# A two-layer mixture-of-experts kernel: tiles in turn, an early finish of the first set, sets of four and four, and new planner data

## The chip, the cores and the metric

One Trainium2 chip, one core. The metric is the device time of one execution in microseconds. The kernel before took 1249.2, 1253.52 and 1255.35 us in three runs (median 1253.52).

## The reference

The input x has 8 batches of 1024 rows with 128 features, float32. There are two layers. In each, xn = layernorm(x), s is a sequence mixer, g is the silu of a mixture of experts, and x becomes x + s * g.

Layer 0: the mixer is linear attention with 16 heads plus an MLP 128-512-128. The expert part is a layernorm, a gelu branch, a router that picks the top 2 of 8 experts, each expert 128-256-128 with gelu, three rotations by matrix exponentials, and a sigmoid gate between the branches.

Layer 1: the mixer is a linear recurrence (32 complex states) with an MLP 128-512-128. The expert part is the top 2 of 8 gated experts plus the mean of two shared ones:

```
h = silu(x @ w1 + b1) * (x @ w2 + b2)        # 128 -> 256, per expert
routed = sum over the 2 chosen e of weight_e * (h_e @ w3_e + b3_e)
shared = mean over 2 shared experts of the same
x = x + mixer(xn) * silu(shared + routed)
```

## The kernel before, in words

Every row goes to two experts. In each layer the batches form **sets** (`SETS`, L34). When all batches of a set are routed, GpSimd has scattered their rows, sorted by expert, into a DRAM buffer `xs[q]` (L1016, steps RP and RQ, 16 scatters per batch). A set is then worked off in **tiles**: a tile is a run of 512 rows ("full") or 256 rows ("half") that belong to one expert. With n pairs in a set there are `NFULL = (n/256 - 8)/2` full and 15 half tiles, so that any split over the experts fits. Sets 0 and 1 are batches 0 to 3 and 4 to 7 in layer 0; sets 2 and 3 are batches 0 to 4 and 5 to 7 in layer 1. `TILES` (L47) lists all tiles, for each set first the full and then the half ones; a tile's number u is `BASE[q] + t`. Set 2 has 16 full and 15 half tiles, set 3 has 8 full and 15 half ones; all in all there are 108 tiles, 48 of them full.

One tile is: SP loads the rows (`LX`, `xg<-xs`, L900) and the expert's weights (`LW`, `ew<-wall`, L916), each into one of three buffers; TensorE transposes the rows (`X0`/`X1`, L1444), multiplies up (`E0u`/`E1u`; L1453 in layer 0, L1256 to L1258 in layer 1) and down (`E0d`/`E1d`, L1266); ScalarE (L1666, L1675) and VectorE (L2194, L2208) work on the intermediate values, VectorE adds the bias into `yo` (L2220 in layer 0, L2225 in layer 1), and GpSimd scatters the rows of `yo` to `ys[q]` in DRAM (L1239; 4 scatters for a full tile, 2 for a half one). `yo` has two buffers, so the add of tile u waits until the scatters of tile u - 2 have landed.

Beside the tiles runs the dense work: in layer 1 the recurrence (BU, FO, Y), its MLP (U1, D1) and the shared experts (SU, SD; their sum goes to DRAM, step SS). L3(b), the layernorm of layer 1, reuses a buffer that D1(b - 3) has to have read. The combination of layer 0 (steps YL, CA to CX) reads `ys` back once a set's tiles are done.

**The finish of a batch in layer 1**: `YF` (SP, L1001 and L1002) loads the two routed rows per token into `yy` and the shared part into `ain`; `FS` scales and adds on ScalarE (L1745) and VectorE (L2347, L2351); `FU` takes the silu (ScalarE, L1751), multiplies by the mixer and adds the residual (VectorE, L2357, L2358); `OU` (L1005) stores the batch. Two buffer pairs take turns, even batches in `yy`, `ain`, `zr`, odd ones in `yy2`, `ain2`, `zr2`. The second pair lies in memory that the dense work uses until its end, and YF(0), the first in the queue, waits for the last dense product D1(7,1) and for all shared outputs.

**What sets the order**: nothing is ordered by hand. `chains()` lists the steps of each part of the work, `needs()` says what each waits for, `WORK` and `HALF` give each step's cost on each engine in us, and `schedule()` simulates the five engines and picks, among the steps that could start soonest, the one with the highest priority: length of the tail of dependent work plus the part's constant in `PULL`. The result is a fixed order for each engine's queue (`ORDERS`) and the PSUM bank of each product. All queues are in order: what waits at the head holds all behind it.

Of the kernel before, what the change touches and what calls it, by code (L numbers as in the profile page):

```python
# [33 lines left out]
SETS = [[0, 1, 2, 3], [4, 5, 6, 7], [0, 1, 2, 3, 4], [5, 6, 7]]  # L34
# [12 lines left out]
TILES = [(q, t) for q in range(NQ) for t in range(NTILE[q])]  # L47
BASE = [TILES.index((q, 0)) for q in range(NQ)]
# [41 lines left out]
def banks_of(s, i):  # L90
# [4 lines left out]
    if s == "E0d" and rows_of(*i) == CH:  # L95
# [21 lines left out]
HALF = {"X0": "PE .31 ACT .45 DVE .25", "E0u": "PE 1 ACT .9", "E0d": "PE 1.05 DVE .45 POOL 2.4",  # L117
        "X1": "PE .31 ACT .36 DVE .7", "E1u": "PE 1.6 ACT .9 DVE .9", "E1d": "PE 1.05 DVE .4 POOL 2.4"}
# [5 lines left out]
def work(s, i):  # L124
# [4 lines left out]
    if s in HALF and rows_of(*i) == CH:  # L129
# [8 lines left out]
PULL = {"start": 26.57, "rows": 4120.92, "late": 245.6, "rest": -1202.64, "norm": -866.48, "route": 1948.18,  # L138
        "prep": 3277.3, "split": -356.49, "att": 11, "mlp": 121.03, "lambda": -1707.88, "gamma": -3742.77,
        "again": -2058.28, "dot": -403.86, "spill": -470.96, "tails": 643.25, "tables": -685.36, "weights": -2069.71,  # L140
        "lx": -3228.11, "lw": -1204.92, "x": -14.51, "up": 2111.68, "down": 359.08, "load1": -606.21, "yl": 364.95,
        "comb": -1822.2, "turn": -1158.17, "rank": 35.27, "lru": -7.64, "mlp1": 11.91, "shared": 3083.39,
        "yf": 648.99, "fin": -1519.92, "out": 3150.16}
# [3 lines left out]
def chains():  # L147
# [8 lines left out]
    for b in every:  # L156
# [9 lines left out]
        fin += [("FS", (b,))] + ([("FU", (b - 1,))] if b else [])  # L166
# [14 lines left out]
def needs(s, i, e):  # L181
# [128 lines left out]
    elif on == ("YL", "SP"):  # L310
        out = [(("WL", (0,)), "SP"), (("E0d", (h, NTILE[h] - 1)), "POOL")] + ([(("CS", (b - 1,)), "DVE")] if b else [])
# [49 lines left out]
    elif on == ("SD", "PE"):  # L361
        out = [(("SU", i + (k,)), "DVE") for k in range(4)]
    elif on == ("SD", "DVE") and b:
        out = [(("SS", (b - 1, c)), "SP")]
    elif on == ("SS", "SP"):
        out = [(("SD", i), "DVE")]
    elif on == ("YF", "SP"):
        out = [(("E1d", (h1, NTILE[h1] - 1)), "POOL")] + ([(("FS", (b - 2,)), "DVE")] if b >= 2 else [])
        out += [(("D1", (B - 1, 1)), "DVE"), (("SS", (B - 1, 0)), "SP"), (("SS", (B - 1, 1)), "SP")]
    elif s == "FS":  # L370
        out = [(("YF", i), "SP")] + ([(("FU", (b - 2,)), "DVE")] if b >= 2 and e == "DVE" else [])
    elif on == ("OU", "SP"):
        out = [(("FU", i), "DVE")]
# [65 lines left out]
def schedule(steps, waiting, line, tail):  # L439
# [17 lines left out]
    for _ in range(len(steps)):  # L457
# [21 lines left out]
        if e == "SP":  # L479
            free[e] = at + (1.0 if s in ("LX", "LW") else 0.1)  # L480
            dma = max(dma, at + 0.1) + us
            end = dma + 2.0
        else:
# [3 lines left out]
            free[e] = at + us  # L487
# [133 lines left out]
def fused_kernel(nc, x, wpack, wdown, mats, vecs, rows, gates, ebias, gens, consts, fill_in, steps, out):  # L621
    with ExitStack() as ctx:
# [210 lines left out]
        def _(sp):  # L833
# [56 lines left out]
            def load_rows(q, t):  # L890
                u = BASE[q] + t
                if t == 0:
# [10 lines left out]
            def load_weights(q, t):  # L903

                u, layer = BASE[q] + t, q // NSETS
# [12 lines left out]
            for s, i in ORDERS["SP"]:  # L918
# [70 lines left out]
                elif s == "YF":  # L989
# [1433 lines left out]
```

## Time and profile before

| | us |
|---|---|
| median of three runs | 1253.52 |
| the profiled execution: time | 1250.35 |
| its span | 1248.2 |
| TensorE busy, share | 1027.7, 82% |
| VectorE | 818.7, 66% |
| ScalarE | 687.9, 55% |
| GpSimd | 634.5, 51% |
| mean granted TensorE clock | 0.915 |

Busy is the time in which an instruction of the engine ran; the clock is the share of full speed that TensorE was granted. The page's strip of 40 slices of 31.2 us:

```profile
PE   5769678797988987889789999888999999899640
DVE  6999899534964641578484788876454757454566
PEclk9799789799888998999899998889999999999775
GB/s 321 176 79 59 96 170 170 122 128 130 130 114 90 88 86 232 209 203 119 149 100 54 107 77 95 196 54 179 232 166 126 126 153 165 234 159 231 343 190 235
```

Each digit is the busy share of a slice in tenths. TensorE is least busy at the two ends. The chain of work that ended last gives 29% of the span to TensorE, 12% to VectorE, 8% to DMA and 6% to GpSimd.

### The profile page before, as it was taken

To read this page: it belongs to the slowest core of one execution; us is meant where nothing else is said; L and a number is where in the kernel's file an instruction comes from. 1 tells how busy PE (TensorE), PEld (TensorE's weight loads), DVE (VectorE), ACT (ScalarE), POOL (GpSimd) and SP (SyncE) were. 2 spreads that over 40 slices of the span, in tenths; PEclk is the share of its full clock that TensorE was granted. 3 is DMA by queue.
4 is the path that set the end of the run, shared out by engine and by line. 5 is a ranking of instruction groups with operands and counts; after the bars stand their busy time and mean duration, and the time that the engine had idled before them with its cause. 6 is when DMAs were issued, how large, how long until landed. Compare 5 with 4: busy or idle time off the path is not lost.

```text
span 1248.2 us, 21654 instructions
## 1 busy us (share of the span) xinstructions
PE 1027.7 (82%) x6457; PEld 892.5 (71%) x6457; DVE 818.7 (66%) x2614; ACT 687.9 (55%) x1308; POOL 634.5 (51%) x811
## 2 busy tenths in 40 slices
PE   5769678797988987889789999888999999899640
PEld 5668567685877876567678888677888898788630
DVE  6999899534964641578484788876454757454566
ACT  5452836764434674678686667453644555434443
POOL 0553707777777734665634623405666446555230
PEclk9799789799888998999899998889999999999775
DMA  9821256444443337664431322515754455757957
GB/s 321 176 79 59 96 170 170 122 128 130 130 114 90 88 86 232 209 203 119 149 100 54 107 77 95 196 54 179 232 166 126 126 153 165 234 159 231 343 190 235
DMA packets 114460, 190.16 MB, mean 152 GB/s; under 512 B 18009, under 2 KB 75369, under 8 KB 113641
## 3 DMA queue, kind: packets, MB, share of 16 engines
q1 hardware_dynamic: 96168, 151.18, 40.6%
q0 software_dynamic: 18176, 37.60, 8.6%
q8 instruction: 53, 0.87, 0.3%
q14 instruction: 63, 0.51, 0.1%
HBM read 130.93 MB, written 68.40 MB: 160 GB/s over the span
## 4 chain that ended last, share of the span: by engine, by line
PE 29%; DVE 12%; DMA 8%; POOL 6%; issue 5%; ACT 2%; SPq 1%; DVEq 0%; POOLq 0%; ACTq 0%
PE bank L1266 12%; PE bank L1256 4%; PE bank L1257 4%; PE bank L1258 4%; POOL xs L1016 4%; DMA ew<-wall 3%; DMA ys<-yo,yidx 2%; POOL ys L1239 2%; DVE zr L2257 2%; PE bank L1453 1%; DVE zr L2347 1%; PE bank L1497 1%; DVE hid L2329 1%; PE bank L1444 1%; DMA xg<-xs 1%
## 5 line engine op out<-in xcount | busy, mean ns | idle before, releaser
L1239 POOL DMA_INDIRECT ys<-yo,yidx x312 | 303.3, 972 | 326.9 <-DVE yo L2225 154.0
L1016 POOL DMA_INDIRECT xs<-zp,sli x256 | 257.3, 1005 | 235.7 <-DVE sli L1829 160.7
L1266 PEld LDWEIGHTS bank<-ew,hid 128*128 128x128 f32 x1248 | 158.5, 201 | 26.8 <-ACT hid L1666 14.5
L1266 PE MATMUL bank<-ew,hid 128*128 128x129 f32 (+1 forms) x1248 | 164.3, 285 | 15.7 <-ACT hid L1666 10.4
L1266 PE MATMUL bank<-lf,hid 128*128 128x128 f32 x1024 | 128.6, 287 | 3.6 <-DVE hid L2329 2.9
L1266 PEld LDWEIGHTS bank<-lf,hid 128*128 128x128 f32 x1024 | 125.6, 203 | 7.5 <-issue 4.4
L1675 ACT ACTIVATE hid<-bank,ew 128x256 f32<-128x256 f32 (+1 forms) x108 | 59.1, 568 | 99.4 <-PE bank L1258 79.9
L2220 DVE TENSOR_TENSOR yo<-bank,ew 128x258 f32<-128x258 f32 x78 | 31.6, 423 | 107.9 <-PE bank L1266 59.3
L1256 PE MATMUL bank<-xhi,ew 128*128 128x256 f32 (+1 forms) x216 | 79.1, 366 | 23.8 <-DVE hid L2208 14.8
L1453 PE MATMUL bank<-xt,ew 128*128 128x256 f32 (+1 forms) x216 | 80.1, 504 | 14.5 <-DVE pause L2234 7.0
L1256 PE MATMUL bank<-thi,wr 128*128 128x512 f32 x160 | 75.9, 474 | 5.8 <-DVE hid L2329 4.8
L2208 DVE SCALAR_TENSOR_TENSOR hid<-bank,ew,hid 128x256 f32<-128x256 f32 (+1 forms) x108 | 61.4, 597 | 25.6 <-ACT hid L1675 23.6
L2225 DVE TENSOR_TENSOR yo<-bank,ew 128x256 f32<-128x256 f32 (+1 forms) x54 | 29.3, 543 | 72.1 <-PE bank L1266 61.8
L1257 PE MATMUL bank<-xlo,ew 128*128 128x256 f32 (+1 forms) x216 | 74.1, 343 | 0.0
L1258 PE MATMUL bank<-xhi,ew 128*128 128x256 f32 (+1 forms) x216 | 74.1, 343 | 0.0
L1666 ACT ACTIVATE hid<-bank,ew 128x256 f32<-128x256 f32 (+1 forms) x108 | 55.1, 565 | 26.5 <-issue 15.3
L1266 PE MATMUL bank<-m0d,hid 128*128 128x128 f32 x512 | 62.4, 282 | 5.9 <-ACT hid L1640 5.8
L1256 PEld LDWEIGHTS bank<-xhi,ew 128*128 128x128 f32 x216 | 43.0, 199 | 33.7 <-DVE hid L2208 16.1
L1453 PEld LDWEIGHTS bank<-xt,ew 128*128 128x128 f32 x216 | 40.4, 202 | 36.5 <-issue 25.1
L1266 PEld LDWEIGHTS bank<-m0d,hid 128*128 128x128 f32 x512 | 60.5, 197 | 8.4 <-issue 8.3
L1444 PE MATMUL bank<-con,xg 128*128 128x128 f32 x312 | 51.9, 292 | 16.3 <-DVE yo L2220 6.2
L1257 PE MATMUL bank<-tlo,wr 128*128 128x512 f32 x160 | 64.2, 401 | 0.0
(369 smaller groups left out, 2438.5 us busy)
## 6 DMA issues: line engine op xcount, KB each, us to landing
ew<-wall SPq DMA_DIRECT2D x54, 706.0 KB
ew<-wall SPq DMA_DIRECT2D x54, 322.5 KB
xg<-xs SPq DMA_DIRECT2D x48, 260.0 KB, 3.4
yy<-ys SPq DMA_DIRECT2D x8, 1032.0 KB, 5.8
yy<-ys SPq DMA_DIRECT2D x8, 1024.0 KB, 6.5
xg<-xs SPq DMA_DIRECT2D x60, 130.0 KB, 3.1
ys<-yo,yidx POOLq DMA_INDIRECT x312
xs<-sel_in SPq DMA_DIRECT2D x32, 130.0 KB, 3.0
```

Of the source, the lines that this page charges most:

```text
L1016: g.indirect_dma_start(xs[SET_OF[layer][b]], bass.IndirectOffsetOnAxis(ap=sli[:, c, t:t + 1], axis=0), zp[:, n % ZR, k, :], None).then_inc ...
L1239: g.indirect_dma_start(ys[q], bass.IndirectOffsetOnAxis(ap=yidx[:, u % 4, j:j + 1], axis=0), yo[:, u % 2, j, 0:w], None).then_inc(ysd[u % ...
L1256: mm(bank, wh, xh, start=start, stop=False)
L1257: mm(bank, wh, xl, start=False, stop=False)
L1258: return mm(bank, wl, xh, start=False, stop=stop)
L1266: ins = mm(bank[:, o * n:(o + 1) * n], hid[:, h, j * P:(j + 1) * P], w(k), start=(k == 0), stop=(k == len(slots) - 1))
L1444: ins = tr(bank[:, j * P:(j + 1) * P], xg[:, u % XR, j, 0:P], ident)
L1453: fill(s, i, mm(take(s, i, k)[:, 0:n], blk(up, k), x0, start=True, stop=True), k)
L1666: a_(hid[:, hidden_slot(s, i, k), 0:n], bank[:, 0:n], ACT.Gelu, bias=ew[:, u % ER, o + k:o + k + 1])\
L1675: a_(hid[:, hidden_slot(s, i, k), 0:n], bank[:, 0:n], ACT.Silu, bias=ew[:, u % ER, o + k:o + k + 1])\
L2208: v.scalar_tensor_tensor(out=h, in0=bank[:, 0:n], scalar=ew[:, u % ER, o:o + 1], in1=h, op0=ALU.add, op1=ALU.mult).then_inc(empty, 1)
L2220: v.tensor_tensor(yo[:, u % 2, 2 * j:2 * j + 2, :], bank[:, 0:2 * YW].rearrange("p (q n) -> p q n", n=YW), row, ALU.add).then_inc(empty, 1)
```

## The change

1. Layer 1 has sets of four and four batches; each set of the kernel then has 12 full and 15 half tiles, the total is 108 and 48 full as before.
2. Within a set full and half tiles take turns (full 0, half 0, full 1, half 1, ..., and the last three half ones). `NUMBER` gives a tile's place; buffers, queues and semaphores go by it.
3. `END_BUFFER` gives each batch its finish buffer, its place there and the batch before it in that buffer. Batches 0 to 3, 5 and 7 use the first pair, 4 and 6 the second. YF(0) waits for the end of layer 0's combination (`f_ready`), a batch of the first set for its own shared outputs; only batch 4, the first in the second pair, waits for D1(7,1) and all shared outputs.
4. `WORK`, `HALF` and the DMA latency in `schedule()` get other numbers, `OVERLAP` shortens the time that a step holds its engine there, and `PULL` has other constants. All queue orders of both layers may differ.
5. A tile's scatters also wait for `idx_ready`.

```
-SETS = [[0, 1, 2, 3], [4, 5, 6, 7], [0, 1, 2, 3, 4], [5, 6, 7]]
+SETS = [[0, 1, 2, 3], [4, 5, 6, 7], [0, 1, 2, 3], [4, 5, 6, 7]]
-TILES = [(q, t) for q in range(NQ) for t in range(NTILE[q])]
-BASE = [TILES.index((q, 0)) for q in range(NQ)]
+TILES = [(q, t) for q in range(NQ) for t in sorted(range(NTILE[q]), key=lambda t: (t, 0) if t < NFULL[q] else (t - NFULL[q], 1))]
+NUMBER = {i: u for u, i in enumerate(TILES)}
+BASE = [min(u for (p, _), u in NUMBER.items() if p == q) for q in range(NQ)]
+LAST = [[t for p, t in TILES if p == q][-1] for q in range(NQ)]
+END_BUFFER = {}
+for _b in range(B):
+    _k = int(SET_OF[1][_b] == NQ - 1 and (_b - SETS[-1][0]) % 2 == 0)
+    _before = [b for b in END_BUFFER if END_BUFFER[b][0] == _k]
+    END_BUFFER[_b] = _k, len(_before), _before[-1] if _before else None
...
-        fin += [("FS", (b,))] + ([("FU", (b - 1,))] if b else [])
+        done = [s for s, _ in fin].count("FU")
+        fin += [("FU", (k,)) for k in range(done, END_BUFFER[b][2] + 1 if END_BUFFER[b][1] else done)] + [("FS", (b,))]
+        done = [s for s, _ in fin].count("FU")
+        fin += [("FU", (k,)) for k in range(done, b)]
...
             free[e] = at + (1.0 if s in ("LX", "LW") else 0.1)
-            dma = max(dma, at + 0.1) + us
-            end = dma + 2.0
+            dma = max(dma, at + 0.6) + us
+            end = dma + 1.8
...
-            free[e] = at + us
+            free[e] = at + us - OVERLAP[e]
...
-                    if b == 0:
-                        for c in range(NC):
-                            sp.wait_ge(sh_out[c], 16 * B)
+                    k, n, before = END_BUFFER[b]
+                    if n == 0 and k == 0:
+                        sp.wait_ge(f_ready, B)
+                    elif n == 0:
                         read_out(sp, "D1", (B - 1, 1))
-                    if b >= 2:
-                        sp.wait_ge(fy_ready, b - 1)
-                    yt, at = ((yy[:, :, 0:2 * P], ain), (yy2[:], ain2))[b % 2]
+                    for c in range(NC):
+                        sp.wait_ge(sh_out[c], 16 * (B if k and n == 0 else b + 1))
+                    if n:
+                        sp.wait_ge(fy_ready, before + 1)
+                    yt, at = ((yy[:, :, 0:2 * P], ain), (yy2[:], ain2))[k]
...
                     read_out(pool, s, i, len(banks_of(s, i)) - 1)
+                    pool.wait_ge(idx_ready, u + 1)
```

## Rows read from the trace of the kernel before

**Rows 1.** Stretches: length, busy us by engine, clock, DMA share, GB/s.

```profile
900.00:950.00 50.00, 49.92 (x330) 44.63 (x329) 24.69 (x51) 22.69 (x38) 28.86 (x31) 1.00 0.48 149
...
1050.00:1100.00 50.00, 46.49 (x299) 40.30 (x298) 25.47 (x49) 21.46 (x33) 25.26 (x28) 1.00 0.63 191
...
1150.00:1200.00 50.00, 30.48 (x203) 27.74 (x201) 30.35 (x78) 25.57 (x64) 15.64 (x16) 0.82 0.94 317
```

**Rows 2.** The same table for three stretches of the end.

```profile
1062.00:1157.00 95.00, 88.58 (x603) 79.21 (x604) 45.76 (x93) 41.48 (x67) 50.38 (x53) 1.00 0.65 209
...
1157.00:1213.00 56.00, 31.28 (x186) 28.57 (x184) 34.52 (x83) 26.74 (x70) 15.48 (x16) 0.76 0.83 280
...
1213.00:1248.00 35.00, 0.00 (x0) 0.00 (x0) 25.61 (x47) 11.23 (x28) 2.24 (x3) 0.55 0.68 216
```

**Rows 3.** TensorE's waits, 1157 to 1213: us in total, times, longest.

```profile
PE bank L1256 <- DVE hid L2208: 11.8, 2, 8.3
PE bank L1256 <- DMA ew<-wall: 4.4, 3, 1.7
PE bank L1266 <- DVE hid L2208: 4.3, 3, 1.4
```

**Rows 4.** VectorE's timeline, 1191 to 1204: start, us, operation.

```profile
1191.38 2.18 DVE L2347 SCALAR_TENSOR_TENSOR zr<-yy,w,ain 128x128 f32<-128x128 f32 x8
1193.59 1.23 DVE L2351 TENSOR_TENSOR zr<-zr,yy 128x1024 f32<-128x1024 f32 x1
1194.73 1.22 DVE L2357 TENSOR_TENSOR zr<-zr,res 128x1024 f32<-128x1024 f32 x1
1195.99 1.23 DVE L2358 TENSOR_TENSOR xz<-xz,zr 128x1024 f32<-128x1024 f32 x1
...
1203.08 0.87 DVE L2208 SCALAR_TENSOR_TENSOR hid<-bank,ew,hid 128x256 f32<-128x256 f32 x2
```

**Rows 5.** SP's timeline: the first loads of the finish, and of the last set.

```profile
1157.09 0.39 SPq L1001 DMA_DIRECT2D yy<-ys  x1
...
1217.24 0.37 SPq L1001 DMA_DIRECT2D yy<-ys  x1
```

**Rows 6.** GpSimd's timeline: the last route scatter, the last scatter of tile outputs.

```profile
1059.14 0.96 POOL L1016 DMA_INDIRECT xs<-zp,sli  x1 [0.30 <-issue]
...
1214.90 1.00 POOL L1239 DMA_INDIRECT ys<-yo,yidx  x1 [0.30 <-issue]
```

**Rows 7.** DMA issues: count, KB each, median us to landing.

```profile
ew<-wall SPq DMA_DIRECT2D x54, 706.0 KB
...
yy<-ys SPq DMA_DIRECT2D x8, 1024.0 KB, 6.5
...
ain<-shd SPq DMA_DIRECT2D x8, 512.0 KB, 7.6
```

**Rows 8.** Stretches: full tiles alone, and the dense stretch before.

```profile
849.00:936.00 87.00, 85.58 (x526) 74.17 (x525) 43.68 (x74) 41.16 (x62) 57.20 (x60) 0.99 0.63 204
750.00:850.00 100.00, 84.79 (x443) 70.86 (x442) 82.96 (x281) 55.77 (x106) 27.49 (x28) 0.85 0.33 110
```

**Rows 9.** TensorE's timeline: first and last operation of one half tile.

```profile
1137.07 0.38 PE L1444 MATMUL bank<-con,xg 128*128 128x128 f32 x2
...
1138.67 1.05 PE L1266 MATMUL bank<-ew,hid 128*128 128x128 f32 x8
```

**Rows 10.** ScalarE's timeline: the first scaling of the last set.

```profile
1224.15 2.44 ACT L1745 ACTIVATE yy<-yy,w 128x128 f32<-128x128 f32 x8 [12.12 <-DMA ain<-shd]
```

**Rows 11.** GpSimd's timeline: end of batch 3's scatter, first tile output of layer 1.

```profile
763.30 0.96 POOL L1016 DMA_INDIRECT xs<-zp,sli  x1 [0.30 <-issue]
...
848.75 0.95 POOL L1239 DMA_INDIRECT ys<-yo,yidx  x1 [47.34 <-DVE yo L2225]
```

**Rows 12.** TensorE's waits, 850 to 1157.

```profile
PE bank L1256 <- DMA ew<-wall: 4.3, 7, 1.2
```

**Rows 13.** Line L2220 in full: idle before it, us and times.

```profile
  DMA ys<-yo,yidx: 42.0, 9
```

More of the change, by code:

```diff
@@ L136 @@
 ENGINES = ("PE", "DVE", "ACT", "POOL", "SP")
[L138 to L143, printed above, removed]
+PULL = {"start": -2703.1, "rows": 1399.92, "late": -2603.19, "rest": -2136.41, "norm": -2219.42, "route": 841.15,
+        "prep": 2319.18, "split": -277.07, "att": -52.16, "mlp": 1965, "lambda": -4239.01, "gamma": -431.42,
+        "again": -695.95, "dot": -2440.36, "spill": 2496.71, "tails": -1606.94, "tables": 123.42,
+        "weights": -9209.48, "lx": -4038.92, "lw": -313.49, "x": -34.16, "up": 4668.83, "down": 3382.12,
+        "load1": -4698.48, "yl": -2402.91, "comb": -3691.36, "turn": -1731.29, "rank": -23.28, "lru": 50.77,
+        "mlp1": 2047.53, "shared": 2377.76, "yf": 7525.51, "fin": 2816.14, "out": 3114.54}
+OVERLAP = {"PE": 0.2, "DVE": 0.09, "ACT": 0.11, "POOL": 0.0}
 LINKS = []
@@ L310, in needs @@
     elif on == ("YL", "SP"):
-        out = [(("WL", (0,)), "SP"), (("E0d", (h, NTILE[h] - 1)), "POOL")] + ([(("CS", (b - 1,)), "DVE")] if b else [])
+        out = [(("WL", (0,)), "SP"), (("E0d", (h, LAST[h])), "POOL")] + ([(("CS", (b - 1,)), "DVE")] if b else [])
     elif on == ("CA", "DVE"):
@@ L367, in needs @@
     elif on == ("YF", "SP"):
-        out = [(("E1d", (h1, NTILE[h1] - 1)), "POOL")] + ([(("FS", (b - 2,)), "DVE")] if b >= 2 else [])
-        out += [(("D1", (B - 1, 1)), "DVE"), (("SS", (B - 1, 0)), "SP"), (("SS", (B - 1, 1)), "SP")]
+        out = [(("E1d", (h1, LAST[h1])), "POOL")] + ([(("FS", (END_BUFFER[b][2],)), "DVE")] if END_BUFFER[b][1] else [])
+        last = B - 1 if END_BUFFER[b][:2] == (1, 0) else b
+        out += [(("CS", (B - 1,)), "DVE"), (("D1", (last, 1)), "DVE"), (("SS", (last, 0)), "SP"), (("SS", (last, 1)), "SP")]
     elif s == "FS":
-        out = [(("YF", i), "SP")] + ([(("FU", (b - 2,)), "DVE")] if b >= 2 and e == "DVE" else [])
+        out = [(("YF", i), "SP"), (("CX", (B - 1,)), "DVE"), (("LS", i), "DVE")]
+        out += [(("FU", (END_BUFFER[b][2],)), "DVE")] if END_BUFFER[b][1] and e == "DVE" else []
+    elif on == ("FU", "DVE"):
+        out = [(("D1", (b, 1)), "DVE"), (("L3", i), "ACT")]
     elif on == ("OU", "SP"):
@@ L890, in load_rows @@
             def load_rows(q, t):
-                u = BASE[q] + t
-                if t == 0:
+                u = NUMBER[q, t]
+                if u == BASE[q]:
                     sp.wait_ge(x_fill[q], 16 * (E + 1))
@@ L903, in load_weights @@
             def load_weights(q, t):
-                u, layer = BASE[q] + t, q // NSETS
+                u, layer = NUMBER[q, t], q // NSETS
                 if u == 0:
@@ L993, in _ @@
                         outputs_done(sp, q)
-                    if b == 0:
-                        for c in range(NC):
-                            sp.wait_ge(sh_out[c], 16 * B)
+                    k, n, before = END_BUFFER[b]
+                    if n == 0 and k == 0:
+                        sp.wait_ge(f_ready, B)
+                    elif n == 0:
                         read_out(sp, "D1", (B - 1, 1))
-                    if b >= 2:
-                        sp.wait_ge(fy_ready, b - 1)
-                    yt, at = ((yy[:, :, 0:2 * P], ain), (yy2[:], ain2))[b % 2]
-                    sp.dma_start(yt, yv[q][b - SETS[q][0]]).then_inc(yy_in[b % 2], 16)
-                    sp.dma_start(flat(at[:]), shd[b]).then_inc(yy_in[b % 2], 16)
+                    for c in range(NC):
[3 more added lines that the diff above has]
+                    yt, at = ((yy[:, :, 0:2 * P], ain), (yy2[:], ain2))[k]
+                    sp.dma_start(yt, yv[q][b - SETS[q][0]]).then_inc(yy_in[k], 16)
+                    sp.dma_start(flat(at[:]), shd[b]).then_inc(yy_in[k], 16)
                 elif s == "OU":
@@ L1446, in _ @@
                 elif s == "E0u":
-                    u = BASE[i[0]] + i[1]
+                    u = NUMBER[i]
                     pe.wait_ge(ew_in[u % ER], 16 * (u // ER + 1))
@@ L1454, in _ @@
                 elif s == "E0d":
-                    u = BASE[i[0]] + i[1]
+                    u = NUMBER[i]
                     down_in = ew[:, u % ER, W0UP:W0UP + 2 * YW]
@@ L1463, in _ @@
                 elif s == "E1u":
-                    u = BASE[i[0]] + i[1]
+                    u = NUMBER[i]
                     pe.wait_ge(ew_in[u % ER], 16 * (u // ER + 1))
@@ L1474, in _ @@
                 elif s == "E1d":
-                    u = BASE[i[0]] + i[1]
+                    u = NUMBER[i]
                     down_in = ew[:, u % ER, W1UP:W1UP + 2 * P]
@@ L1649, in _ @@
                 elif s in ("X0", "X1"):
-                    u = BASE[i[0]] + i[1]
+                    u = NUMBER[i]
                     if u >= 2:
@@ L1741, in _ @@
                     b = i[0]
-                    y = (yy, yy2)[b % 2]
-                    act.wait_ge(yy_in[b % 2], (32 * B if b % 2 == 0 else 0) + 32 * (b // 2 + 1))
+                    k, n, _ = END_BUFFER[b]
+                    y = (yy, yy2)[k]
+                    act.wait_ge(yy_in[k], 32 * (n + 1) + (0 if k else 32 * B))
                     for k, t in enumerate(tiles_of(b)):
@@ L2185, in _ @@
                 elif s in ("X0", "X1"):
-                    u = BASE[i[0]] + i[1]
+                    u = NUMBER[i]
                     if s == "X1":
@@ L2201, in _ @@
                 elif s == "E1u":
-                    u = BASE[i[0]] + i[1]
+                    u = NUMBER[i]
                     for k in range(2):
@@ L2210, in _ @@
                 elif s in ("E0d", "E1d"):
-                    layer, u = i[0] // NSETS, BASE[i[0]] + i[1]
+                    layer, u = i[0] // NSETS, NUMBER[i]
                     dve.wait_ge(ew_in[u % ER], 16 * (u // ER + 1))
@@ L2341, in _ @@
                     b = i[0]
-                    y, a, z = ((yy, ain, zr), (yy2, ain2, zr2))[b % 2]
-                    dve.wait_ge(yy_in[b % 2], (32 * B if b % 2 == 0 else 0) + 32 * (b // 2 + 1))
-                    if b >= 2:
-                        dve.wait_ge(fx_ready, b - 1)
+                    q, n, before = END_BUFFER[b]
+                    y, a, z = ((yy, ain, zr), (yy2, ain2, zr2))[q]
+                    dve.wait_ge(yy_in[q], 32 * (n + 1) + (0 if q else 32 * B))
+                    if n:
+                        dve.wait_ge(fx_ready, before + 1)
                     for k, t in enumerate(tiles_of(b)):
```

16 lines of the change are left out of this document (8 added, 8 removed), and 28 rows, old and new, of the table WORK.

## The prediction

> **What bounds the kernel now.** I read the page's first two parts first, then a table of stretches, then the waits of the stretches in which TensorE is not full, then the timelines of SP and VectorE at the end. The table shows three regimes. From 850 to 1150 us TensorE is busy 46.5 to 49.9 of each 50 us at a granted clock of 0.97 to 1.00: nothing else matters there (rows 1 have the lowest and the highest of these six) [rows 1]. From 750 to 850 it is busy 84.8 of 100 while VectorE is busy 83.0 [rows 8]: a dense stretch with VectorE as the second bound. From 1150 on TensorE falls to 30.5 of 50 and the DMA share rises to 0.94 [rows 1].
>
> The end in detail [rows 2]: 1062 to 1157 is the last full stretch (88.6 of 95 busy); 1157 to 1213 holds the last half tiles and the finishing of the first batches, with TensorE busy 31.3 of 56 at clock 0.76; after 1213 TensorE has nothing. The 24.7 us of idle in the middle one come from few places [rows 3]: 16.1 us (11.8 and 4.3) behind VectorE's `hid`, 4.4 on expert weights, most of the rest on rows of `xg`. VectorE's timeline shows why: a block of finishing work, unbroken from 1191.38 to 1203.08, stands in front of L2208 [rows 4], and TensorE waits 8.3 us for it; a shorter one before it costs the other 3.5. SP's timeline shows where the finishing starts: the first `yy<-ys` is issued at 1157.09, the first of the last set at 1217.24 [rows 5]. The last scatter of tile outputs begins at 1214.90 [rows 6].
>
> **The sum is made against the profiled execution**: span 1248.2, time 1250.35 us. The median of the three runs is 1253.52, 3.2 above it, so the change found is added to both.
>
> **Part 1, the first set's finishing leaves the end.** Four of eight batches no longer wait for the last dense product D1(7,1), only for the combination of layer 0, their own shared outputs and the set's tile outputs. Nothing is removed: per batch a `yy` load of 1 MB, an `ain` load of 0.5 MB and a store as large as that [rows 7], and on VectorE 2.18 + 1.23 + 1.22 + 1.23 = 5.9 us [rows 4]. It moves from 1157 to 1213 into 1062 onward. There VectorE is busy 45.8 of 95 us and the DMA share is 0.65 [rows 2], so four batches' 23.5 us have room. SP's queue is in order, so a YF that stands too early holds the tile loads behind it; so is VectorE's, and an FS that stands too early holds the tiles' adds and products behind it.
> What remains of the 56 us: nine half tiles. One half tile at full clock runs from 1137.07 to 1139.72, 2.65 us [rows 9], so nine are 24 us. The 56 are thus 24 of work, about 7 of low clock (31.3 less 24) and 24.7 of idle. After the change I leave 5 of the 16 us behind VectorE (the blocks are still there, but spread, and many lie beside tiles of 5.7 us that give TensorE more to do), all 8 of the DMA waits (there is more traffic), and 3 of the 7 of low clock. 56 becomes 40: **minus 16**. Bounds: minus 27 (only 5 us lost) to 0 (the stalls merely move).
>
> **Part 2, the last set has four batches and not three.** Its tiles are 12 full and 15 half in place of 8 and 15; a full one is 5.7 us of TensorE (85.6 us busy and 60 scatters, four per full tile, so 15 tiles [rows 8]), so 23 us more after the last set's start and 23 less before it: zero as long as TensorE is full on both sides, as rows 1 have it. But nothing hides the finishing behind the last scatter. From 1217.24 the end took 31 us: some 6.5 until the loads had landed (ScalarE stood 12.12 us, to 1224.15 [rows 10]), then three batches on VectorE, then the store. With four batches one more FS and FU stand there: **plus 6**, the 5.9 of rows 4 (bounds 5 to 9, the upper one if the added load comes late by half of its 6.5).
>
> **Part 3, an earlier start of the second layer's tiles.** The first set needs the scatter of batch 3 (its last at 763.30) and not that of batch 4, which ended at 801.4; the first tile output left at 848.75 [rows 11]. So tile work is at hand some 37 us sooner, in the stretch with 15.2 us of TensorE idle [rows 8]. But VectorE is 83% busy there, and every tile has work for it too. I take **minus 4** (0 to minus 12), nearer to nothing for that reason.
>
> **Part 4, full and half tiles in turn in both layers, and new costs and weights of the planner.** A tile of layer 1 loads 706 KB of weights whatever its rows [rows 7], so taking turns evens the traffic. But in 850 to 1157 TensorE waited only 4.3 us for weights [rows 12]: at most 4 us there. In layer 0 VectorE stood 42.0 us ahead of the adds of tile outputs, until the scatters of two tiles earlier had landed [rows 13]; taking turns puts a longer and a shorter tile between the two, which may shorten or lengthen it. All operations and their counts stay: 108 tiles, 48 full. What else the order does can't be read from a trace of the old one; a few stalls of 4 to 7 us, like those of rows 3, come or go. I take **minus 2**, bounds minus 12 to plus 10. The added wait on idx_ready ahead of a tile's scatter costs nothing: VectorE writes that index before the tile's products, and the same queue of GpSimd already waits for VectorE's later add; behind it stand only further scatters.
>
> Sum: -16 + 6 - 4 - 2 = **-16**: profile 1234, median 1237.5; I say 1237.
>
> **Does the DMA side hold it?** Bytes after 1062 [rows 2]: 209 x 95 + 280 x 56 + 216 x 35 = 43.1 MB. Four more full tiles bring 0.72 of weights and 0.27 + 0.26 of rows in and out each, 5.0 MB; four batches (8.4 MB) come after the last scatter. That leaves 39.7 MB to be moved before it. The forecast puts the last scatter at 1217 - 22 = 1195, 133 us after 1062: 299 GB/s. The highest 50 us at the end is 317 at share 0.94 [rows 1], and the mixed stretch ran at 280 with 0.83 [rows 2]. So it is close, and it is the first rival unless the planner has spread the last set over more time.
> The Trainium skill ("DMA: Bandwidth & Descriptors", Where 436 GB/s comes from) gives about 358 GB/s as the HBM side's limit per core; by it, an estimate, the 39.7 MB need 111 us and DMA would not bind at all. No 50 us of this trace reached that, and 317 at share 0.94 would be 337 at 1.00; the sum keeps to the rows.
>
> **Rivals.**
> (a) *DMA becomes the bound from 1062 on.* For: the 299 GB/s wanted. Against: part of the last set may start before 1062 if batch 7 is routed earlier. At 280 GB/s the 39.7 MB take 142 us, so the last scatter is at 1204 in place of 1217: -13 + 6 = -7, 1246.
> (b) *The gain is given back.* The stalls in the tile stream remain as large (the 12 us block of rows 4) and the other orders cost a few us: 0, 1253.
> (c) *Slower: the finishing blocks the tile stream.* The early batches share one buffer, so each load starts only after the FS before it; it takes 6.5 to 7.6 us to land [rows 7]. If FS stands in VectorE's queue ahead of its data, all tile work behind it stops. Four blocks of 5.9 us with a wait of 3 each are 36 us of VectorE, in place of the 23.5 that cost TensorE 11.8: part 1 gives up to plus 4 and parts 3 and 4 nothing, with part 2 plus 10: 1263. It decides from 6.5 us of TensorE idle per early batch upward: four of these are 26 us, and 56 - 24 - 6 = 26 is all that part 1 has to give once part 2 is paid. A late route would do the same: the end can't come before the last route scatter plus about 6 + 12 x 5.7 + 15 x 2.65 + 7 + 37 = 158 us; that scatter began at 1059.14 [rows 6], so it would have to slip past 1090.
> (d) *Better:* part 1 at 25 and part 3 at its bound: -30, 1223.
>
> **Chances.** Forecast 0.48 (own range 1227 to 1245), (d) 0.09, (a) 0.14 of which 0.08 beyond half a per cent, (b) 0.10, (c) 0.19. A difference within 0.5% (6.3 us) can't be told from none here. Faster 0.48 + 0.09 + 0.08 = 0.65, same 0.06 + 0.10 = 0.16, slower 0.19. The range 1218 to 1258 leaves out the worst of (c) and the best of (d).
>
> **What would show it.** Right: the first `yy<-ys` of layer 1 some 60 us or more ahead of the last `hid<-bank,ew`; in the 56 us before TensorE's end under 15 us of idle and a clock above 0.85; four `yy<-ys` behind the last scatter, and about 37 us from it to the end; the first `ys` scatter of layer 1 before 848. Wrong: a DMA share of 0.9 or more over the last 100 us with waits on `ew<-wall` (a); waits on `ain<-shd` ahead of L2347 amid the tiles, or the last `xs<-zp,sli` later than 1090 (c); or a difference of more than 10 us that has opened by 750, where I expect next to nothing.

## The result, and the profile after

The changed kernel took 1233.74 us in the median of four runs (1229.78 to 1240.56), the kernel before 1251.8 on the same chips. The ratio is 0.9869 with a 95% interval of 0.9825 to 0.9913: by it 16.4 us faster, 11 to 22 (the two medians differ by 18). 1237 was forecast. The profiled execution took 1240.56 us (span 1238.7) and is the longest of the four, so the two traces differ by only 9.5 us: TensorE's work ends 16.0 us earlier, and what follows it takes 6.6 us longer. That this 16.0 is near the 16.4 of the medians is chance.

| | before | after |
|---|---|---|
| span of the profiled execution | 1248.2 | 1238.7 |
| TensorE busy | 1027.7 | 1004.7 |
| mean granted clock | 0.915 | 0.927 |
| TensorE's last product ends | 1212.7 | 1196.7 |
| from the last set's first `yy<-ys` to the end | 31.0 | 37.6 |
| first `yy<-ys` of layer 1 | 1157.1 | 1049.8 |

The table of stretches of the changed kernel (length, busy us of TensorE, its weight loads, VectorE, ScalarE, GpSimd, then clock, DMA share, GB/s) answers to [rows 1] and, with the stretches at the end, to [rows 2] (TensorE's lines L1256, L1266 and L1444 are L1279, L1289 and L1467 in the changed kernel, VectorE's L2208 and L2225 are L2232 and L2249):

```profile
900.00:950.00 50.00, 49.18 (x324) 43.11 (x323) 28.28 (x68) 24.48 (x37) 13.12 (x14) 1.00 0.26 84
...
1050.00:1100.00 50.00, 43.22 (x291) 38.64 (x290) 36.69 (x75) 30.34 (x61) 24.75 (x24) 0.98 0.93 316
...
1150.00:1200.00 50.00, 31.30 (x216) 28.17 (x214) 17.79 (x42) 11.55 (x24) 27.82 (x29) 0.97 0.52 170
```

```profile
1041.00:1141.00 100.00, 85.41 (x545) 76.30 (x543) 60.20 (x128) 48.80 (x97) 46.58 (x46) 0.95 0.78 257
1141.00:1197.00 56.00, 37.69 (x258) 34.10 (x258) 21.80 (x52) 13.83 (x28) 30.57 (x32) 0.97 0.56 188
...
1200.00:1238.00 38.00, 0.00 (x0) 0.00 (x0) 25.46 (x46) 14.62 (x37) 0.00 (x0) 0.50 0.74 236
```

The finishing of batches 0 to 3 now makes the busiest DMA stretch (1050 to 1100, share 0.93), amid full TensorE work. The last 56 us of TensorE are idle for 18.3 in place of 24.7, and the clock there is 0.97 in place of 0.76. But these 56 us hold other work than before: they are tiles alone, and so are the 60 before them, as the last dense product is at 1077.9, where it was at 1156.0. TensorE's waits in 1141 to 1197, answering to [rows 3]:

```profile
PE bank L1279 <- DMA ew<-wall: 8.1, 5, 2.8
PE bank L1467 <- DMA xg<-xs: 5.3, 2, 3.1
PE bank L1289 <- DVE hid L2232: 2.9, 2, 1.4
```

The waits behind VectorE's finishing blocks (16.1 us) are nearly gone from this stretch; waits on loads have grown from 8.0 to 13.4. The end as a whole is no shorter. The last 156 us of TensorE's work, the kernel before first and then the changed one, hold nearly the same number of products (811 and 803) with the same idle (31.2 and 32.9 us): the last 56 us lost 6.4 us of idle, and the 100 us before them went from 6.5 to 14.6.

```profile
1057.00:1213.00 156.00, 124.78 (x811) 111.28 (x809) 82.57 (x179) 69.99 (x139) 69.64 (x73) 0.91 0.72 235
```

```profile
1041.00:1197.00 156.00, 123.10 (x803) 110.40 (x801) 82.00 (x179) 62.63 (x125) 77.16 (x78) 0.96 0.70 232
```

SP's timeline has the finishing loads ([rows 5] before): four spread over 1050 to 1093, four behind the last scatter.

```profile
1049.76 0.39 SPq L1023 DMA_DIRECT2D yy<-ys  x1
...
1093.33 0.38 SPq L1023 DMA_DIRECT2D yy<-ys  x1
...
1201.09 0.38 SPq L1023 DMA_DIRECT2D yy<-ys  x1
...
1217.76 0.37 SPq L1023 DMA_DIRECT2D yy<-ys  x1
```

GpSimd's timeline: the last scatter of batch 3, the first tile output of layer 1 ([rows 11] before: 763.30 and 848.75), the last route scatter and the last scatter of tile outputs ([rows 6]: 1059.14 and 1214.90).

```profile
750.47 0.96 POOL L1038 DMA_INDIRECT xs<-zp,sli  x1 [0.30 <-issue]
...
785.35 0.96 POOL L1262 DMA_INDIRECT ys<-yo,yidx  x1 [33.92 <-DVE yo L2249]
...
1024.93 0.96 POOL L1038 DMA_INDIRECT xs<-zp,sli  x1 [0.30 <-issue]
...
1198.76 0.96 POOL L1262 DMA_INDIRECT ys<-yo,yidx  x1 [0.30 <-issue]
```

The dense stretch [rows 8] and an earlier one, the changed kernel first and then the kernel before:

```profile
250.00:450.00 200.00, 188.97 (x1371) 169.66 (x1369) 131.30 (x409) 120.82 (x227) 132.91 (x248) 0.99 0.43 129
...
750.00:850.00 100.00, 86.82 (x535) 73.90 (x534) 81.97 (x259) 72.05 (x142) 25.06 (x26) 0.98 0.49 156
```

```profile
250.00:450.00 200.00, 170.64 (x1135) 150.62 (x1134) 120.89 (x368) 107.35 (x196) 145.37 (x305) 0.93 0.38 109
```

In 750 to 850 only 2 us of idle went, but the clock rose from 0.85 to 0.98 and TensorE ran 535 products in place of 443. Before that the two kernels change places: the first 100 us are worse (49.2 us busy in place of 67.5), 250 to 450 is better (1371 products in place of 1135), and at 750 they stand nearly level. TensorE up to 750, the kernel before and then the changed one:

```profile
0.00:750.00 750.00, 617.12 (x3903) 533.79 (x3904) 509.80 (x1821) 444.88 (x871) 412.15 (x581) 0.92 0.45 134
```

```profile
0.00:750.00 750.00, 610.08 (x3918) 528.57 (x3919) 510.89 (x1837) 451.22 (x860) 422.95 (x590) 0.92 0.45 136
```

15 products lead at 750 are 106 at 850 (4450 and 4344). At the 159 ns of busy time that a product takes on average in the kernel before (1027.7 us for 6457), 106 are 17 us, the whole lead with which TensorE ends: after 850 nothing more is won. This is an estimate, as products differ in length. A second trace agrees: changed again, below, has 4478 products by 850 (134 more, 21 us) and its TensorE ends 19.9 us earlier than before. So the gain of the changed kernel was made where the tiles of layer 1 now start, beside the dense work.

Up to the end of its work TensorE is idle 7 us more than before (192 in place of 185, summed over the gaps between products) and busy 23 less. The clock accounts for most of the 23. By the trace's record of the granted clock TensorE was busy at the lower of its two levels (0.5, where 1.00 is full speed) for 136.2 us before and for 93.4 after. Products of 512 columns start 0.43 us apart at the lower level and 0.23 apart at the higher one (timeline of late_finish, 1095 to 1108), so 42.8 us less at the lower level give back some 19, an estimate. The other 4 are open.

### The profile page after: what moved, and what is told of

It is laid out like the page before. It is cut to its first block and busy times, and to the rows that moved or that the text cites. A ratio compares the mean times of both kernels' runs of the same rounds, so it can differ in the third digit from the quotient of the medians.

```text
span 1238.7 us, 21772 instructions
## 1 busy us (share of the span) xinstructions
PE 1004.7 (81%) x6457; PEld 874.1 (71%) x6457; DVE 813.1 (66%) x2614; ACT 697.0 (56%) x1313; POOL 638.7 (52%) x811
## 5 line engine op out<-in xcount | busy, mean ns | idle before, releaser
L1262 POOL DMA_INDIRECT ys<-yo,yidx x312 | 309.5, 992 | 335.7 <-DVE yo L2249 164.0
L1289 PEld LDWEIGHTS bank<-ew,hid 128*128 128x128 f32 x1248 | 158.8, 201 | 25.1 <-ACT hid L1689 11.0
L1289 PE MATMUL bank<-ew,hid 128*128 128x129 f32 (+1 forms) x1248 | 164.6, 285 | 14.5 <-ACT hid L1689 7.9
L1289 PE MATMUL bank<-lf,hid 128*128 128x128 f32 x1024 | 124.7, 282 | 14.6 <-DVE hid L2353 12.9
L1289 PEld LDWEIGHTS bank<-lf,hid 128*128 128x128 f32 x1024 | 122.0, 198 | 19.7 <-DVE hid L2353 9.7
L1279 PE MATMUL bank<-xhi,ew 128*128 128x256 f32 (+1 forms) x216 | 77.4, 358 | 23.2 <-DMA ew<-wall 13.8
L2244 DVE TENSOR_TENSOR yo<-bank,ew 128x258 f32<-128x258 f32 x78 | 31.2, 422 | 88.2 <-PE bank L1289 46.7
L2249 DVE TENSOR_TENSOR yo<-bank,ew 128x256 f32<-128x256 f32 (+1 forms) x54 | 29.2, 541 | 74.2 <-PE bank L1289 60.8
L1279 PE MATMUL bank<-thi,wr 128*128 128x512 f32 x160 | 73.6, 460 | 2.5 <-DVE yo L2244 2.2
L1281 PE MATMUL bank<-xhi,ew 128*128 128x256 f32 (+1 forms) x216 | 72.6, 336 | 0.0
L2232 DVE SCALAR_TENSOR_TENSOR hid<-bank,ew,hid 128x256 f32<-128x256 f32 (+1 forms) x108 | 60.4, 595 | 14.8 <-ACT hid L1698 11.1
L1467 PE MATMUL bank<-con,xg 128*128 128x128 f32 x312 | 49.8, 285 | 22.8 <-DMA xg<-xs 9.2
L1279 PEld LDWEIGHTS bank<-xhi,ew 128*128 128x128 f32 x216 | 41.7, 193 | 31.6 <-DMA ew<-wall 16.0
L1281 PE MATMUL bank<-thi,wr 128*128 128x512 f32 x160 | 63.2, 395 | 0.0
L1289 PE MATMUL bank<-m0d,hid 128*128 128x128 f32 x512 | 61.7, 280 | 1.1 <-ACT hid L1663 1.0
```

What stands on the lines that cost most here:

```text
L1262: g.indirect_dma_start(ys[q], bass.IndirectOffsetOnAxis(ap=yidx[:, u % 4, j:j + 1], axis=0), yo[:, u % 2, j, 0:w], None).then_inc(ysd[u % ...
L1279: mm(bank, wh, xh, start=start, stop=False)
L1281: return mm(bank, wl, xh, start=False, stop=stop)
L1289: ins = mm(bank[:, o * n:(o + 1) * n], hid[:, h, j * P:(j + 1) * P], w(k), start=(k == 0), stop=(k == len(slots) - 1))
L1467: ins = tr(bank[:, j * P:(j + 1) * P], xg[:, u % XR, j, 0:P], ident)
L2232: v.scalar_tensor_tensor(out=h, in0=bank[:, 0:n], scalar=ew[:, u % ER, o:o + 1], in1=h, op0=ALU.add, op1=ALU.mult).then_inc(empty, 1)
```

## The experiments

Each ratio is to the kernel before, timed beside it; the runs fall into three such groups: late_finish to index_ring_8, before_new_orders to changed_new_orders, and changed again with the last three. "Changed again" is the changed kernel once more; where a text below gives a distance from the changed kernel and names no other run, it is from the 1234.69 of changed again, whichever group the run is of. "Priorities searched" means that the constants in `PULL` were found by a random search for the shortest schedule in the planner's own simulation, for just that structure.

| kernel | median us | ratio (95%) |
|---|---|---|
| changed again | 1234.69 | 0.9879 (0.9844 to 0.9913) |
| late_finish | 1245.6 | 0.9961 (0.9936 to 0.9987) |
| no_turns | 1331.95 | 1.0674 (1.0638 to 1.0711) |
| old_planner | 1332.33 | 1.0675 (1.0627 to 1.0723) |
| index_ring_8 | 1237.07 | 0.9915 (0.9891 to 0.9938) |
| before_new_orders | 1222.08 | 0.9766 (0.9712 to 0.9819) |
| no_turns_new_orders | 1225.98 | 0.9814 (0.977 to 0.9858) |
| five_three_new_orders | 1236.44 | 0.9896 (0.9853 to 0.9939) |
| changed_new_orders | 1243.75 | 0.9953 (0.9926 to 0.9981) |
| old_structure_early | 1220.54 | 0.9766 (0.9742 to 0.9789) |
| old_structure_late | 1232.1 | 0.9847 (0.982 to 0.9874) |
| light_weights | 1221.31 | 0.9764 (0.9738 to 0.9789) |

**The changed kernel once more.**

> The changed kernel itself, so that the variants of this call stand beside it on one chip: 1230 to 1240.

1234.69, inside the range.

**The early finish undone.**

```
-    _k = int(SET_OF[1][_b] == NQ - 1 and (_b - SETS[-1][0]) % 2 == 0)
+    _k = _b % 2
...
-                    if n == 0 and k == 0:
-                        sp.wait_ge(f_ready, B)
-                    elif n == 0:
+                    if n == 0:
                         read_out(sp, "D1", (B - 1, 1))
...
-                        sp.wait_ge(sh_out[c], 16 * (B if k and n == 0 else b + 1))
+                        sp.wait_ge(sh_out[c], 16 * B)
```

`needs()` says the same to the planner, so the orders may change too.

> The changed kernel with only its early finish undone: even and odd batches take turns in the two finish buffers and the first YF waits for D1(7,1) and all shared outputs, as before; sets of four, turns and the new planner data stay. Theory A (the gain is the finishing of four batches moved off the end): it loses 12 to 20 us against the changed kernel (about 1250), the first finishing load comes at the last dense product or later, and TensorE's idle before its end grows. Theory B (the gain is the planner's new data or the turns): within 5 us of the changed kernel. A third case: dense work ends at 1078 in the changed kernel, so the finishing may start early even with the wait, and little is lost.

10.9 us slower than changed again by the medians, 10.3 by the ratios (about 5 either way); beside index_ring_8, which has the orders of the changed kernel and was timed together with late_finish, 8.5 by the medians and 5.7 by the ratios (about 4 either way). The order of TensorE's products is the same in both kernels for the first 5745 of 6457, and SP's queue is the same until the first finishing load. The first finishing load comes at 1079.88, just behind the last dense product (1078.7): only 30 us later than in the changed kernel. The table of stretches of late_finish, and the three longest holes in TensorE's timeline there:

```profile
1030.00:1080.00 50.00, 50.00 (x344) 45.17 (x343) 23.76 (x48) 23.66 (x38) 23.14 (x25) 1.00 0.58 186
1080.00:1110.00 30.00, 21.90 (x126) 18.70 (x123) 20.68 (x48) 17.40 (x42) 13.66 (x15) 0.89 1.04 367
1110.00:1160.00 50.00, 34.72 (x204) 30.55 (x205) 28.37 (x59) 14.99 (x32) 20.86 (x22) 0.86 0.63 199
```

```profile
1095.37 0.79 PE L1277 MATMUL bank<-xhi,ew 128*128 128x512 f32 x1 [5.19 <-DMA ew<-wall]
1114.30 3.75 PE L1287 MATMUL bank<-ew,hid 128*128 128x128 f32 x16 [5.34 <-DVE hid L2230]
1125.33 0.77 PE L1277 MATMUL bank<-xhi,ew 128*128 128x512 f32 x1 [4.68 <-issue]
```

TensorE was full until the dense work ran out at 1080. Then all four finishes fell into the tiles-alone stretch within 20 us, with the DMA engines full (1.04, 367 GB/s), a 5.2 us hole on weights, one of 5.3 behind VectorE, and the clock down to 0.86. But the traces place only a part of the loss there. The last 715 products, those behind the shared sequence, in late_finish and then in changed again (late_finish's line numbers are two lower than the changed kernel's):

```profile
1058.70:1202.60 143.90, 110.92 (x715) 98.83 (x713) 75.08 (x164) 53.81 (x112) 69.25 (x72) 0.92 0.69 231
```

```profile
1052.70:1192.80 140.10, 107.83 (x715) 96.87 (x713) 73.97 (x164) 55.82 (x114) 70.20 (x72) 0.95 0.72 237
```

3.8 us longer: 3.1 of them busy time, at a clock of 0.92 in place of 0.95, and 0.7 idle (the changed kernel's first trace has 141.2 us for the same 715). The other 6.0 us of the distance between these two traces stand before 1053, where both run the same order; TensorE's busy time at the lower clock level up to there was 100.5 us in place of 82.0, and why is open. So the early finish is worth 6 to 11 us by the times. That its traffic and VectorE work are cheaper beside dense products is shown for some 4 of them, through the clock and not through idle time.

**The old order of tiles; the old planner data.**

```
-TILES = [... for t in sorted(range(NTILE[q]), key=lambda t: (t, 0) if t < NFULL[q] else (t - NFULL[q], 1))]
+TILES = [... for t in range(NTILE[q])]
```

> The changed kernel with the old order of tiles within a set (12 full, then 15 half). Theory A: the turns are worth little, since TensorE waited only 4 us for weights before: within 6 us of the changed kernel, perhaps with DMA waits of 5 to 10 us amid the half tiles, because the half tiles now stand alone at the end with 3 us of weights for 2.65 us of TensorE. Theory B (turns carry the gain): 10 us or more slower.

```
-(WORK, HALF, PULL, OVERLAP, latency of the changed kernel)
+(those of the kernel before, no OVERLAP)
```

> The changed kernel with the old costs, priorities, DMA latency and no overlap in the planner. The old constants were not made for these sets. Theory A: 0 to 10 us slower, the early finish still happens (first finishing load over 60 us ahead of TensorE's end). Theory B (the gain is the planner's data): 15 us or more slower, all of the gain gone.

Both are some 98 us slower than the changed kernel, far more than any theory reckoned with, and both in the same way: the constants were made for another structure. For no_turns that is shown below, where the same structure with other priorities takes 1226. In both kernels the scatter of batch 3 is done by 778, yet SP loads weights for the fourth tile of layer 1 only at 957 and 961 (785.8 in the changed kernel). The dense work goes first, and tiles are left for the end. no_turns, in 850 to 950 and in 1150 to the end of TensorE's work:

```profile
850.00:950.00 100.00, 87.04 (x482) 67.67 (x481) 47.58 (x113) 41.36 (x62) 22.97 (x24) 0.97 0.07 24
1150.00:1288.00 138.00, 101.64 (x606) 89.08 (x606) 70.94 (x159) 46.83 (x105) 70.66 (x72) 0.88 0.71 230
```

A DMA share of 0.07, and later 36 us of idle in 138. These two runs say nothing of turns or costs alone. They show that a part of such a change can't be judged with priorities made for another structure; hence the searches below. The planner itself foresees it: the length that `schedule()` returns, run from each kernel's own text, is 1232.9 for the changed kernel and 1316.6 for no_turns.

**Orders alone, on the kernel before.** `SETS`, `TILES` and the finish of the kernel before; step costs, overlap and latency of the changed kernel, the idx_ready wait, priorities searched.

> The kernel before with its sets of five and three, its full-then-half tiles and its late finish, but with the changed kernel's step costs, overlap and DMA latency, and with priorities found anew by a random search for just this structure (idx_ready wait included). Theory A (the early finish carries most of the gain, the orders little): within 5 us of the kernel before, since the finishing still starts at the last dense product. Theory E (new orders alone carry it): 10 us or more faster than before, at 1240 or less.

1222.08, 28 us faster than before and 13 faster than the changed kernel: theory A as I had it (orders worth little) falls. In the trace TensorE's work ends at 1184.2, 28.5 us earlier than before; 17 of these are less idle and 12 less busy time. Its finish is the late one; but its last dense product is at 1057.0, 99 us earlier than before, so the finishing starts at 1058. Its last set has three batches, and from that set's first load to the end it takes 30.9 us.

```profile
1058.07 0.39 SPq L998 DMA_DIRECT2D yy<-ys  x1
...
1188.58 0.38 SPq L998 DMA_DIRECT2D yy<-ys  x1
```

**No turns, priorities searched.** The edit of no_turns with another `PULL`.

> The changed kernel with full tiles first, then half ones, and with priorities searched for this structure, so that the order is not one made for other tiles. Theory A: within 6 us of the changed kernel (turns worth little). Rival (the turns even out weights and are worth much): over 1242, with waits on weights and rows well above the 17 us of the changed kernel's last 97 us.

1225.98, 9 us faster than the changed kernel: outside theory A (within 6), and the opposite of the rival (turns are worth much, over 1242), which falls. That turns cost something is not shown, as the next run says.

**The changed kernel, priorities searched again.**

> The changed kernel with priorities searched again, nothing else. It shows how much the order alone moves one structure: expected within 6 us of the changed kernel. If it differs by 10 us or more, differences of that size between the other variants say nothing about their structure.

1243.75: 9 us slower than with its own constants, although the planner's simulation has it slightly shorter (1229.8 in place of 1232.9). Outside the 6 expected. So differences of up to 10 us between kernels with different priorities can't be put down to their structure.

**Sets of five and three, turns, early finish, priorities searched.**

```
-SETS = [[0, 1, 2, 3], [4, 5, 6, 7], [0, 1, 2, 3], [4, 5, 6, 7]]
+SETS = [[0, 1, 2, 3], [4, 5, 6, 7], [0, 1, 2, 3, 4], [5, 6, 7]]
```

> The changed kernel with sets of five and three in layer 1, early finish and turns kept, priorities searched for it. By the prediction's part 2 the three-batch last set saves 6 us behind the last scatter (31 in place of 37.6 us); by part 3 the later start of the tiles costs 4. Expected: 31 to 32 us from the first finishing load of the last set to the end, total within 5 us of the changed kernel. Rival: the later start costs more than the shorter end gives, over 1240.

1236.44, within 2 us of the changed kernel. The end is 31.0 us (1203.89 to 1234.9), as before; with four batches it was 37.6 and 37.7 (changed, no_turns_new_orders). The difference of 6.6 is part 2 of the prediction, and it stands in every trace of this study: 30.9 to 31.0 in the five kernels whose last set has three batches, 37.6 to 38.0 in all others; whether the total gains by it is within the spread of the orders.

**The old structure with the early finish, and without it.** Sets of five and three, full tiles first, `END_BUFFER` kept, priorities searched; then the same priorities with the edit of late_finish.

> Sets of five and three and full-then-half tiles as in the kernel before, with the early finish (batches 0 to 4 and 6 in the first buffer pair, 5 and 7 in the second) and priorities searched for it. The search alone brought the kernel before to 1222. If the early finish has a worth of its own, this is faster still: 1208 to 1218, with the finishing loads of the first set beginning before the last dense product. If the finish's place does not matter once the orders are good: 1218 to 1226.

> The kernel of old_structure_early with the same priorities and only the early finish undone: the counterpart to late_finish in another structure. There undoing it cost about 11 us. Theory A (early finish is worth about 10 us whatever the orders): 8 to 14 us slower than old_structure_early. Rival (its worth depends on how much time lies between the last dense product and the end of the tiles): 3 to 7 us.

1220.54 and 1232.1, 11.6 us apart. The first is the fastest complete kernel of the study with before_new_orders (1222.08; they can't be told apart), and lies where the text put the case that the finish's place does not matter once the orders are good. The gap of 11.6 agrees with late_finish and with theory A. In these two traces the order of products is the same up to 951.2 us, and both reach that point at the same time; from there the work takes 235.3 and 245.3 us, with 49.7 and 60.1 us of idle:

```profile
951.20:1186.50 235.30, 185.58 (x1171) 165.60 (x1169) 125.97 (x320) 89.19 (x183) 116.82 (x119) 0.88 0.68 218
```

```profile
951.20:1196.50 245.30, 185.18 (x1171) 165.57 (x1169) 125.76 (x320) 93.81 (x186) 115.77 (x119) 0.89 0.65 208
```

Here the loss is idle and not clock. But the planner, seeing other waits, also moved the route of batch 7 from 994 to 1037, so this pair does not show the finish alone. Beside before_new_orders it shows that a search which knows of the late finish makes up for nearly all of the 11 us.

**The index ring.** The last set, alone on TensorE, has 26 us of idle in its last 97. Orders as in the changed kernel:

```
-        yidx = sb("yidx", [P, 4, 4], I32)
+        yidx = sb("yidx", [P, 8, 4], I32)
...
-                    if u >= 4:
-                        dve.wait_ge(ysd[u % 2], sent_before(u - 2, u % 2))
+                    if u >= 8:
+                        dve.wait_ge(ysd[u % 2], sent_before(u - 6, u % 2))
```

> The changed kernel, same orders, but eight index buffers for the scatters instead of four, so that VectorE's index step of tile u waits for the scatters of tile u-8 and not of u-4. In the last 97 us of tiles of the changed kernel TensorE is idle 26 us and VectorE stands 20 us in that step. Theory C (the loop from a scatter's landing over VectorE's queue to the next loads bounds the last set): TensorE's idle there falls by 8 us or more and the time by 5 to 12 us. Rival D (the idle is the landing time of the tile loads with only three buffers, or DMA bandwidth): no change in time, the waits on weights and rows stay at 17 us. As VectorE then waits at the add of the outputs (two buffers, u-2) instead, a part of the wait may only move.

1237.07: no gain in time. VectorE's waits in the last 97 us, the changed kernel and then index_ring_8:

```profile
DVE yo L2249 <- PE bank L1289: 27.1, 13, 3.2
DVE yidx L2223 <- DMA ys<-yo,yidx: 20.4, 7, 4.7
```

```profile
DVE yo L2249 <- PE bank L1289: 41.5, 17, 5.0
DVE yo L2249 <- DMA ys<-yo,yidx: 5.7, 1, 5.7
```

The 20.4 us are gone and VectorE waits for TensorE in most of their place. TensorE's idle in the last 97 us is 22.2 us, where the two traces of the changed kernel have 26.1 and 25.7: 4 less and not 8, and the time did not fall by 5. Theory C falls as the main bound; a gain of a few us could hide in the spread, as the changed kernel was not timed beside this run.

**Light weights.**

```
-                n = (W0UP + W0REST, W1UP + W1REST)[layer]
+                n = (W0UP + W0REST, W1UP + W1REST)[layer] if q < NQ - 1 else P
...
```

> The changed kernel with the same orders, but the last set's tiles load 64 KB of their 706 KB of weights (what is left out: the rest of those weights; old ones are used). Theory D (the last set, alone on TensorE, waits for the landing of its loads): TensorE's idle in the last 97 us of tiles falls from 26 by 10 us or more and the time by as much. Theory C (the loop over scatters and VectorE's index step bounds it): the waits only change their name, time within 4 us.

1221.31, 13.4 us faster than changed again. TensorE's idle from 1030 to the end of its work, changed again first:

```profile
1030.00:1193.00 163.00, 130.53 (x865) 117.19 (x863) 86.14 (x189) 66.37 (x132) 80.31 (x82) 0.96 0.71 233
```

```profile
1030.00:1178.00 148.00, 128.84 (x863) 116.10 (x861) 86.57 (x188) 65.92 (x132) 80.41 (x82) 0.97 0.45 137
```

32.5 and 19.2: 13.3 less. In the last 97 us alone it fell by 8 (theory D had said 10 or more), so some 5 of it came from 1030 to 1095, where the finishing loads run beside the tiles. TensorE's waits on weights, 10.4 us in changed again, are gone, and those on rows fell from 8.3 to 5.4. So the last set waits for its loads. That it is their landing time and not bandwidth is argued and not shown: lighter loads help both. For it speaks that the DMA engines are busy at only 0.56 to 0.61 in the last stretch, and that with three buffers loads are issued three tiles ahead at most. Against it, for the 5 us won between 1030 and 1095, stands a DMA share of 0.85 there: bandwidth may have its part. A fourth buffer would test this directly; it wasn't tried.

## Why the prediction was right, point by point

**The number**: -16 forecast, -16.4 measured (11 to 22). Part 2 was right. Part 1 was taken too large and part 3 too small, and the two errors cancelled: that the number fits is luck.

**Part 1, the finishing moved, -16**: the forecast said that the 56 us at the end become 40. In the traces the end did not get shorter: the last 156 us of TensorE's work have the same products and the same idle in both kernels. The 16.1 us of waits behind VectorE became 2.9 in the last 56 us, and the clock there rose from 0.76 to 0.97, but other stalls came into the 100 us ahead. What the sum missed is that the dense work would end 78 us sooner. The 56 us at the end are therefore no longer nine half tiles with finishing amid them, but tiles that wait for loads. Undone in the changed kernel (late_finish), the early finish is worth 6 to 11 us by the times, within the stated bounds of 0 to 27 and less than taken.

**Part 2, +6**: 6.6. The best of the terms: a shared serial end is read off the timeline and scales by its batches.

**Part 3, -4 (0 to -12)**: the term that was sized too small. The tiles did start 63 us earlier (785.35 in place of 848.75), and TensorE's lead over the kernel before grew from 15 to 106 products in 750 to 850, some 14 us (91 at 159 ns, an estimate). The forecast looked for the gain in the 15 us of idle, of which only 2 went; the worth was in the clock (0.85 to 0.98), which the sum had left out of this part. Whether the sets of four or the new orders did it is not shown: before_new_orders, with sets of five and three, runs 529 products in the same 100 us.

**Part 4, -2 for the orders, bounds -12 to +10**: in this kernel the net up to 750 is small (15 products), as "next to nothing" by 750 had it, but as a balance of large shifts: 130 products behind at 250, 106 ahead at 450. As a bound on what orders can do, -12 to +10 failed: new orders took 28 us off the kernel before, another set of constants put 9 on the changed kernel, and constants of another structure 98.

**The sum by differences**: with late_finish for part 1, 3 and 4 together are -16.4 - 6.6 plus 6 to 11, so -12 to -17 and not -6. This holds only as far as the parts add up, and the runs with other constants show that they need not.

**The signs**: the first finishing load came 145 us ahead of the last `hid<-bank,ew` (60 asked), the clock was 0.97 (over 0.85), four loads stood behind the last scatter with 37.6 us to the end (37), and the first tile output came at 785 (before 848). One failed: idle in the 56 us before TensorE's end was 18.3 us, where under 15 was asked. A slip in rival (d): part 1 at 25 and part 3 at its bound add up, with parts 2 and 4, to -33 and not -30.

**DMA, rival (a)**: its sign (a share of 0.9 or more over the last 100 us) did not come; the share was 0.59 in the last 97 us of TensorE's work. The trace has 316 GB/s over 50 us and late_finish 367 over 30, so the 337 that I extrapolated as a ceiling was too low; the strip of the kernel before already has a slice of 31 us with 343. The limit of about 358 that the Trainium skill gives ("DMA: Bandwidth & Descriptors", Where 436 GB/s comes from), a stack's bandwidth divided between two cores, is exceeded in late_finish's stretch, so for this kernel on one core it doesn't hold as a ceiling on all bytes moved; its verdict, that DMA would not bind, agrees with the traces as far as the average rate goes. Still light_weights shows 13 us lost to weight loads, which neither reading gave.

**Rivals (b) and (c)** did not come as told. After the change ScalarE's longest wait for finishing data (14.6 us) lies where nothing of the tiles is left, as before, and the last route scatter came at 1024.93, not past 1090. Of (b) one half is in the traces: the idle at the end did remain as large, but the kernel gained elsewhere.

## What to carry to other kernels

Where the order of all queues comes out of a planner with fitted priorities, those priorities are part of the change: an edit to the structure and one to the constants can't simply be summed, and undoing a part with the constants kept can measure the misfit alone (98 us here). Search the constants anew for the kernel before as well, before any gain is put down to structure; here that alone gave more than the whole change. Run the planner's simulation before forecasting: it gives 1316.6 for no_turns (measured 1331.95), 1220.0 for before_new_orders (1222.08) and 1241.1 for late_finish (1245.6), though it misses changed_new_orders (1229.8, 1243.75) by 14, and with the old costs it gives 1324.0 for the kernel before (1253.52). Before a gain is put down to the end of a kernel, count in both traces how many products are done at a few moments; here the lead was there by 850. Compare stretches that hold the same work, and not the last 56 us of each. A set of tiles left alone at the end waits for its loads even at a DMA share of 0.6.

## What the runs showed of the hardware

- A stretch of 30 us moved 367 GB/s on one core at a DMA share of 1.04, and 50 us in changed again 332 at 0.98 (the share adds up what each packet took, so it can pass 1):

```profile
1050.00:1100.00 50.00, 43.18 (x291) 39.34 (x291) 36.88 (x75) 28.72 (x59) 22.51 (x22) 0.94 0.98 332
```

- A change of order can show up in the granted clock and not in idle: the same 6457 products took TensorE 1004.7 us busy in place of 1027.7, at a mean clock of 0.927 in place of 0.915, with 7 us more idle. TensorE was busy at the lower clock level for 93.4 us in place of 136.2.
- It need not: in before_new_orders 17 of the 28.5 us by which TensorE ends earlier are less idle.
